# The eight-expert sum and the output addition: from GpSimd to VectorE

## What was changed

The sum over the eight experts was three additions on GpSimd, each of half the width of the one before. It becomes one `tensor_reduce` over a strided view (sum over the expert, 128 results) into a f32 buffer, and a copy that casts it into `vfa`, both on VectorE. The output addition is the same instruction, on VectorE, behind "sg". The planner places both in VectorE's order, and the loads of x and the stores follow the new times. The semaphores `g_y` and `g_add1` become `v_y` and `v_add1`.

```diff
@@ the planner, order_engines
         for t in range(32):
-            pool.append((self.g_end[Group("Y", 0, 2 * t + 1)] + 3.0, "vsum", t))
+            dve.append((self.g_end[Group("Y", 0, 2 * t + 1)] + 2.8, "vsum", t))
...
             dve.append((max(self.first_of[(7, 0)] + 18 + 7.4 * k, kt + 24), "sg", k))
+            dve.append((max(self.first_of[(7, 0)] + 18 + 7.4 * k, kt + 24) + 0.7, "add1", k))
...
-            sp.append((ts - 9.2 if k < 4 else max(ts - 9.2, when[("sg", k - 4)] + 3.5), "xload", k))
+            ta = when[("add1", k)]
+            sp.append((ts - 9.2 if k < 4 else max(ts - 9.2, when[("add1", k - 4)] + 3.0), "xload", k))
...
-            pool.append((ts + 0.3, "add1", k))
-            sp.append((ts + 3.0, "store", k))
+            sp.append((ta + 0.3, "store", k))
@@ line_up: "add1" is given 1.1 ticks, "vsum" 1.7
-        CLASS = {"evac": 0, "pve": 0, "xm": 1, "aw": 1, "gate": 1, "red": 2}
+        CLASS = {"evac": 0, "pve": 0, "xm": 1, "aw": 1, "gate": 1, "vsum": 1, "red": 2}
...
+        for t in range(32):
+            want[("vsum", t)] = [("evac", Group("Y", 0, 2 * t + 1))]
+            if t >= 2:
+                want[("evac", Group("Y", 0, 2 * t))] = [("vsum", t - 2)]
+            want[("add1", t)] = [("sg", t)]
@@ alloc
+        s.vs = s.ones[:]
@@ gpsimd_prog
-            elif kind == "vsum":
-                yt = s.yt[y % 2]
-                if y == 0:
-                    e.memset(s.vfa.rearrange("p (t w) -> p t w", w=130)[:, :, 128:130], 1.0)
-                e.wait_ge(sem["v_fe"], PLAN.g_no[Group("Y", 0, 2 * y + 1)] + 1)
-                e.tensor_tensor(yt[:, 0:512], yt[:, 0:512], yt[:, 512:1024], ALU.add)
-                e.drain()
-                e.tensor_tensor(yt[:, 0:256], yt[:, 0:256], yt[:, 256:512], ALU.add)
-                e.drain()
-                e.tensor_tensor(s.vfa[:, y * 130:y * 130 + 128], yt[:, 0:128], yt[:, 128:256], ALU.add
-                                ).then_inc(sem["g_y"], 1)
...
-            elif kind == "add1":
-                e.wait_ge(sem["v_sg"], y + 1)
-                e.wait_ge(sem[f"dXl{y % 4}"], 16 * (y // 4 + 1))
-                e.tensor_tensor(s.xs[y % 4][:, 0:896], s.xs[y % 4][:, 0:896], s.ssl[y % 4],
-                                ALU.add).then_inc(sem["g_add1"], 1)
@@ vector_prog
+            elif kind == "add1":
+                e.drain()
+                e.wait_ge(sem[f"dXl{y % 4}"], 16 * (y // 4 + 1))
+                e.tensor_tensor(s.xs[y % 4][:, 0:896], s.xs[y % 4][:, 0:896], s.ssl[y % 4],
+                                ALU.add).then_inc(sem["v_add1"], 1)
+            elif kind == "vsum":
+                if y == 0:
+                    e.memset(s.vfa.rearrange("p (t w) -> p t w", w=130)[:, :, 128:130], 1.0)
+                e.drain()
+                e.tensor_reduce(s.vs, s.yt[y % 2].rearrange("p (ee d) -> p d ee", ee=8), AX.X, ALU.add)
+                e.drain()
+                e.tensor_copy(s.vfa[:, y * 130:y * 130 + 128], s.vs).then_inc(sem["v_y"], 1)
```

More of the change, by code:

```diff
@@ L346, in ticks @@
             return {"E": 1.0, "L": 0.5}.get(y.kind, 0.78)
-        return {"pve": 0.5, "fin": 2.3 if kind == "fin" and y[0] < 7 else 1.4, "xm": 1.35, "aw": 1.35, "gate": 1.35, "sg": 0.75, "sgl": 1.1,
+        return {"pve": 0.5, "fin": 2.3 if kind == "fin" and y[0] < 7 else 1.4, "xm": 1.35, "aw": 1.35, "gate": 1.35, "sg": 0.75, "add1": 1.1, "vsum": 1.7, "sgl": 1.1,
                 "route1": 5.0, "route2": 2.5}[kind]
     def line_up(self, items):
-        CLASS = {"evac": 0, "pve": 0, "xm": 1, "aw": 1, "gate": 1, "red": 2}
+        CLASS = {"evac": 0, "pve": 0, "xm": 1, "aw": 1, "gate": 1, "vsum": 1, "red": 2}
         PATIENCE = {1: 1.5, 2: 1.8, 3: 5.0}
@@ L488, in alloc @@
                "a_gx", "p_qk", "a_ex", "p_pv", "v_rd", "g_mk", "v_pve", "v_fin", "p_fg", "v_fe",
-               "v_xm", "p_xm", "v_aw", "a_th", "v_g", "v_sg", "v_sgl", "g_add1", "v_o7", "g_y"]
+               "v_xm", "p_xm", "v_aw", "a_th", "v_g", "v_sg", "v_sgl", "v_add1", "v_o7", "v_y"]
         )
@@ L601, in sync_prog @@
                 else:
-                    e.wait_ge(sem["g_y"], 32)
+                    e.wait_ge(sem["v_y"], 32)
                 e.dma_start(s.wb[y % 2], bass.AP(d["wT"].tensor, tile * 1024, [[0, 128], [1, 1024]])
@@ L618, in sync_prog @@
                 if y >= 4:
-                    e.wait_ge(sem["g_add1"], y - 3)
+                    e.wait_ge(sem["v_add1"], y - 3)
                 else:
@@ L643, in sync_prog @@
                 tile = super_tiles(y // 4)[y % 4]
-                e.wait_ge(sem["g_add1"], y + 1)
+                e.wait_ge(sem["v_add1"], y + 1)
                 e.dma_start(outr[:, tile, 0:896], s.xs[y % 4][:, 0:896]).then_inc(sem[f"dO{y % 4}"], 16)
@@ L1232, in vector_evac @@
             if t >= 2 and half == 0:
-                e.wait_ge(sem["g_y"], t - 1)
+                e.wait_ge(sem["v_y"], t - 1)
             op = e.tensor_tensor(s.yt[t % 2][:, half * 512:half * 512 + 512].rearrange("p (c d) -> p c d", d=128),
```

## The computation

```python
xn = layernorm(x)                                    # x: (8, 4096, 1024), one (4096, 1024) per core
# main attention: 16 heads of 64; the softmax runs over all keys, the causal mask is applied after it
alpha = softmax((xn @ Wq)(xn @ Wk)^T / 8); alpha = where(causal, alpha, 0); s = alpha @ (xn @ Wv)
# gated attention: 8 experts, one head of 128
q, k, v = einsum('tc,ecd,te->td', xn, proj, m)       # m: mask of the experts of a token
attn_out = causal_softmax(q k^T / sqrt(128)) @ v
f = einsum('td,edc,te->tc', attn_out, o_proj, m * routing_weights)
return x + s * silu(f)
```

## The kernel as it stood

| | before |
|---|---|
| time, median of 3 runs | 2250.41 us (2245.35 to 2351.16) |
| the profiled execution | 2246.78 us, span of its slowest core 2245.2 us |
| busy: ScalarE (ACT) | 2064.0 us, 92% |
| busy: TensorE matmul (PE) | 1937.1 us, 86% |
| busy: VectorE (DVE) | 1416.0 us, 63% |
| busy: GpSimd (POOL) | 301.9 us, 13% |
| chain that ended last | PE 57%, ACT 18%, issue 14%, DVE 6%, GpSimd's own work 0% |

### One profiled run, no edit

The page is one execution under the profiler, slowest core; times in us unless marked ns, Lnnn a source line. Parts: engine busy times, 40 slices in busy tenths (PEclk is TensorE's granted clock), DMA queues, the critical chain, the costliest instruction groups (busy, mean ns, idle before and its releaser), DMA issues.

```text
span 2245.2 us, 67714 instructions; the slowest of 8 cores (2230.3 to 2245.2 us)
## 1 busy us (share of the span) xinstructions
PE 1937.1 (86%) x23982; PEld 1136.4 (51%) x24214; DVE 1416.0 (63%) x5022; ACT 2064.0 (92%) x2288; POOL 301.9 (13%) x337
## 2 busy tenths in 40 slices
PE   2879998999899999999899998997777788898886
PEld 2645664566555665566544444445544444454444
DVE  5647766777666776777667777774444557755542
ACT  3679999999999999999999999998999999999898
POOL 0020000000000000000222222221000000022232
PEclk9979999999999999999999999998999989999997
DMA  7491011101011011101400000002000012189885
GB/s 179 136 93 25 14 21 20 21 16 21 14 21 21 16 20 19 21 16 21 49 4 11 7 11 9 6 11 41 6 9 9 24 38 73 64 223 260 248 249 182
DMA packets 131239, 126.24 MB, mean 56 GB/s; under 512 B 90720, under 2 KB 107360, under 8 KB 130912
## 3 DMA queue, kind: packets, MB, share of 16 engines
q1 hardware_dynamic: 79840, 107.21, 16.7%
q0 software_dynamic: 51072, 14.68, 6.7%
HBM read 103.85 MB, written 32.70 MB: 61 GB/s over the span
## 4 chain that ended last, share of the span: by engine, by line
PE 57%; ACT 18%; issue 14%; DVE 6%; DMA 2%; POOLq 1%; DVEq 1%; ACTq 0%; POOL 0%; SPq 0%
PE RG L882 19%; ACT EB L1340 17%; PE PVB L933 12%; PE FB L966 6%; PE FB L1003 4%; PE FB L973 4%; PE FB L1013 4%; PE FB L997 3%; PE FB L999 3%; DVE EB L1157 3%; DMA WS<-g_sp 2%; PE RG L861 1%; PE RG L836 1%; DVE XM L1049 1%; ACT XM L1316 1%
## 5 line engine op out<-in xcount | busy, mean ns | idle before, releaser
L1340 ACT ACTIVATE EB<-RG 128x1024 bf16<-128x1024 f32 (+2 forms) x2176 | 1981.9, 1032 | 112.8 <-PE RG L882 88.2
L1157 DVE SCALAR_TENSOR_TENSOR EB<-EB 128x256 bf16<-128x256 bf16 (+3 forms) x1904 | 741.2, 435 | 277.8 <-ACT EB L1340 271.2
L882 PE MATMUL RG<-QT,KTb 64*128 64x256 bf16 (+1 forms) x2688 | 238.6, 274 | 67.4 <-ACT EB L1340 62.0
L933 PEld LDWEIGHTS PVB<-VAb,EB 128*128 128x128 bf16 x5216 | 194.2, 98 | 133.9 <-issue 133.6
L882 PE MATMUL RG<-QT,KTa 64*128 64x256 bf16 (+1 forms) x2176 | 211.1, 275 | 54.7 <-ACT EB L1340 49.2
L933 PE MATMUL PVB<-VAb,EB 128*128 128x65 bf16 (+1 forms) x5216 | 249.1, 189 | 10.0 <-DVE AO L1178 4.4
L703 POOL TENSOR_SCALAR_AFFINE_SELECT MT<-EB 128x512 bf16<-128x512 bf16 x128 | 100.1, 783 | 1158.8 <-ACT EB L1340 1121.5
L997 PE MATMUL FB<-XM,EW 128*128 128x256 bf16 x1024 | 238.7, 272 | 2.7 <-issue 2.0
L933 PEld LDWEIGHTS PVB<-VAa,EB 128*128 128x128 bf16 x4224 | 169.2, 99 | 140.5 <-issue 140.2
L966 PE MATMUL FB<-xnT,WS 128*128 128x512 bf16 x796 | 220.2, 384 | 22.6 <-issue 5.0
L999 PE MATMUL FB<-XM,EW 128*128 128x256 bf16 x1024 | 238.5, 272 | 0.0
(11 more groups left out here) (132 smaller groups left out, 1746.1 us busy)
## 6 DMA issues: line engine op xcount, KB each, us to landing
EW<-x SPq DMA_DIRECT2D x32, 512.0 KB, 6.0
XM<-wT SPq DMA_DIRECT2D x32, 512.0 KB, 6.0
MB<-mT SPq DMA_DIRECT2D x16, 512.0 KB, 4.4
g_sp<-EW SPq DMA_DIRECT2D x32, 256.0 KB, 4.3
s_sp<-S SPq DMA_DIRECT2D x112, 64.0 KB, 1.7
KTa<-x SPq DMA_DIRECT2D x16, 448.0 KB, 7.5
VAa<-s_sp SPq DMA_DIRECT2D x32, 224.0 KB, 7.7
WS<-g_sp SPq DMA_DIRECT2D x32, 224.0 KB, 7.8
```

The lines of the kernel that those rows point to most:

```text
L882: mm = e.matmul(bank[:, h * 512 + c0:h * 512 + c0 + w], sta[64 * h:64 * h + 64, s0:s0 + 128], mov[64 * h:64 * h + 64, m0:m0 + w], start=Tr ...
L933: mm = e.matmul(s.PVB[:, o:o + w], sta, V[:, v0:v0 + w], start=(first and y == 0), stop=(end and y + 1 == len(todo)), skip_group_check=True)
L1157: op = e.scalar_tensor_tensor(a, a, 1.0, b, ALU.mult, ALU.add, accum_out=s.PART[:, col:col + 1])
L1340: e.activation(s.unit_cols(u, s.eb(u)), s.unit_cols(u, s.RG[u % 3][:, :]), AF.Exp, scale=(SC_FFN if x.kind == "F" else SC_MAIN)).then_inc( ...
```

## Measured

The edit hardly moved the run time (+0.39%).

The changed kernel takes 2254.66 us (median) against 2244.74 us for the kernel before (21 runs of each): the ratio is 1.0039 with a 95% interval of 1.002 to 1.0058. That is within 2%, but slower by some 9 us (0.39%), where about 7 us to the good had been forecast. (The medians count every execution; the ratios leave out those in which one die had a lower clock, which are up to 7% longer whatever the kernel.)

A forecast was written before the change was run, and what follows sets the result against it. ScalarE was taken to bound the kernel in both stretches; some 5 us back in the summing slices and perhaps 2 us at the last sum, the output stretch giving or taking a few: 2250.4 - 7 = about 2244 us, between 2228 and 2260.

The forecast's parts named there:

- the size of the sum: VectorE, per tile: reduction over 1024 values at most 1.4 us, copy about 0.2 us; 32 x 1.6 = 51 us added.
- about even on VectorE: Summing stretch: 51 us of added VectorE work roughly offsets 42 us of removed stalls, random stalls replaced by planned work.
- The strongest counter-case: Sums and output additions in VectorE's order delay evacuations; TensorE, ScalarE stand about 0.5 us at 64 places: about 2268 us.
- the stalls: VectorE beside GpSimd's additions: about 1.3 us per tile, 42 us, should go; ScalarE gets back some 5 us over seven slices.
- the wait for the last sum: Where the first matmul on the summed values waits for the last sum: perhaps 2 us gained.
- the output additions do no harm: Output stretch: at most 1.2 us each, 39 us in all; VectorE busy from 31 to about 39 of 56 us, which it can hold.

## Review

### Why the prediction was wrong, and what in it was right

**The main cause.** The changed kernel took 2254.66 us against 2244.74 us, 0.39% more. The sum of the eight experts holds VectorE for 2.35 us at each of 32 places in its order. There it holds back the evacuation of the one bank that TensorE fills next, TensorE's scores come late, and ScalarE, which bounds the kernel, stands. The stretch with the sums, measured on ScalarE's exponentials (from the start of number 1080 to that of number 1470, mean of eight cores), grew from 386.1 to 397.8 us. With the reduction left out and all else in place it took 382.4 us. With the sum as three contiguous additions (1.66 us with their gaps) it took 384.9 us, and the whole kernel was at 0.9965 of the kernel before; with one more instruction that only makes those three additions longer it took 400.8 us. So it is the sum's duration at its places, not that it stands on VectorE.

**The step that failed: the size of the sum.** The prediction priced the reduction over 1024 values at no more than 1.4 us, by doubling an addition of 512 that took 0.69 us, and the copy at 0.2 us, 1.6 us in all. The reduction took 1.925 us, the copy 0.23 us, and the gaps 0.19 us. This term decided the sign: at 1.66 us a sum the kernel is faster by 0.35%, some 8 us and much as forecast, and at 2.35 us slower.

Why was the price wrong? Not because a reduction is another kind of instruction. The kernel before has reductions that read their values side by side (core 2, columns as in the groups above):

```profile
L1191 DVE TENSOR_REDUCE cs<-PART 128x4 f32<-128x32 f32 x112 | 15.6, 181 | 5.5 <-issue 0.5
...
L1256 DVE TENSOR_TENSOR XM<-lg,invr 128x256 f32<-128x256 f32 x1 | 0.4, 425 | 0.1
L1260 DVE TENSOR_REDUCE rmax<-XM 128x32 f32<-128x256 f32 x1 | 0.4, 420 | 0.1
```

Over 256 values such a reduction takes as long as an addition, 0.42 us. Carried on in a straight line from its 32 and 256 values, it would take 0.42 + 768 x 0.239/224 = 1.24 us for 1024 (an estimate), below the prediction's bound. The changed kernel's reduction reads each group of eight with 512 bytes between the values and took 0.69 us more than that. The Trainium skill, page "SBUF — State Buffer", section "Specifications (TRN2)", says that SBUF has 16-byte cachelines and that each cross to a new line pays a penalty. The 1.925 us agree with that. No run reads the same 1024 values side by side by a reduction, so the stride as the reason is made likely and not shown.

**The step that failed with it: "about even on VectorE" was taken to cost ScalarE nothing.** The prediction weighed 51 us of added work against 42 us of stalls removed, and charged no delay for the rest. VectorE's busy time in the stretch rose by 15 us (core 7: 293.4 us from 1130 to 1528 us, against 278.4 us from 1130 to 1516 us before), more than the 9 us of those two terms, above all by the size of the reduction. But busy time was also the wrong measure. Three sums of 32, which the planner had put right ahead of the finishing chain of a row block (the small instructions that divide its rows by their denominators), cost 2.2, 2.0 and 2.5 us; with the same work, but these three behind the next evacuation, the stretch took 392.4 instead of 397.8 us.

How long may a sum be? The planner counts it as 1.7 ticks, and a tick is 386.1/390 = 0.99 us by the exponentials, so it reckoned with 1.68 us. Three additions of 1.66 us fit that, and cost 2.5 us against no reduction at all, nearly all of it at those three places, 1.2 us each: there even 1.66 us is too long. The 0.69 us beyond it cost 12.9 us more. That the planner's figure is the knee for the other 29 fits the lengths measured (1.66 and 2.35 us); it was not varied, and no length between was run.

**The strongest counter-case was right in kind, and for the sums in price.** It said that an instruction added to VectorE's order holds back an evacuation, and TensorE and then ScalarE stand, for 0.5 us at each of 64 places. That happened at the sums: the reduction cost 15.4 us at 32 places, 0.48 us each on average, though unevenly. The other 32 places, the output additions, cost nothing that can be seen. Its total of 2268 us does not follow from its own terms: 64 x 0.5 = 32 us on 2250.4 us, less the 7 us hoped for, is 2275 us. The prediction had the right mechanism in hand and gave it almost no weight.

**Right: the stalls, and what they were worth.** The prediction expected about 42 us of VectorE time back, and 5 us of the stretch. The additions on the exponentials that read 256 values fell from 561 to 437 ns, 323 x 0.124 = 40 us. In the kernel before with GpSimd's sum cut to its last instruction, the stretch fell from 386.1 to 381.2 us, 4.9 us. Forty microseconds of an engine that is not the bottleneck bought five.

**Right in kind, too small: the wait for the last sum.** About 2 us were expected where TensorE first uses the summed values. The stretch behind the sums (exponentials 1470 to 1620) became 4.6 us shorter. What TensorE waited for there (its waits from 1500 to 1560 us, core 7: us in total, times, longest), before and changed; `PVB` takes the products with the values, `EW` holds the summed values:

```profile
PE PVB L933 <- POOL EW L752: 3.8, 1, 3.8
```

```profile
PE PVB L924 <- DVE EW L1076: 0.9, 1, 0.9
```

That is 2.9 of the 4.6 us; the rest was not traced. Every kernel without GpSimd's long additions has this gain: the stretch took 142.5 to 143.5 us in all seven of them, against 147.1 us.

**Right: the output additions do no harm.** They take 1.10 us each on VectorE (1.2 forecast). The stretch with them (exponentials 1920 to 2175) took 271.8 us on average over the five kernels that have them there and 271.6 us over the three with them on GpSimd.

**The sum, as measured.** In the stretch with the sums: the stalls gone, -4.9 us; the new order with its copy, 382.4 - 381.2 = +1.2 us; the reduction, +15.4 us; together +11.7 us. The stretch behind it gives -4.6 us, and the rest lies within its spread. The five differences of the profiled executions add to 7.6 us, and the timed ratio 1.0039 is 8.8 us of 2244.7. The forecast was -5 and -2 us, with nothing for the last two terms of the first sum. Its range, 2228 to 2260 us, held the measured time because it was wide, not because the mechanism was right.

### What to carry to other kernels

Before an instruction is moved into the in-order stream of an engine that feeds the bottleneck, compare its duration, with its gaps, with the hole that the order leaves there, not with the engine's busy share: 0.69 us too much at 32 places cost 12.9 us, while the first 1.3 us cost 2.5, and those mostly at the three tightest places. Price an instruction by a row of the same kind and the same access pattern, and if there is none, say that the price is open: here it decided the sign. A halving tree of contiguous additions (1.42 us) beat one strided reduction and a copy (2.16 us) for the same eight-way sum.

### What the runs showed of the hardware

- An addition on GpSimd stretches an instruction of VectorE that runs beside it, if that one reads two tensors of SBUF: 0.41 us became 1.48 us, a small addition of eight values 0.70 instead of 0.17 us, and the mean of the additions on the exponentials was 561 ns against 437. What read PSUM, or a single tensor of SBUF, was not stretched: on core 7 of the kernel before, four evacuations beside such an addition took 691 to 694 ns (those that ran free 690 on average), and six small reductions 181 ns, as the free ones. This agrees with the Trainium skill, page "GPSIMD Engine Reference", section "Specifications", which has the interfaces shared with VectorE's instructions with two SBUF inputs.
- A reduction over 1024 f32 values with 512 bytes between the values of a group took 1.925 us; one over 256 f32 values side by side took 0.42 us, as long as an addition of 256. An addition of 512 pairs, contiguous, took 0.69 us.
- In this kernel the loss from a late evacuation is not smooth in the length of what delays it: the stretch with 32 sums took 382.4 us at 0.32 us a sum (the copy and its gap), 384.9 us at 1.66 us, 397.8 us at 2.35 us and 400.8 us at 2.44 us.
